# A fused S4D, attention and feed-forward kernel: ScalarE's order and TensorE's filler products in the chunk phase

**Trace summary.** The page is one execution under the profiler, slowest core; times in us unless marked ns, Lnnn a source line. Parts: engine busy times, 40 slices in busy tenths (PEclk is TensorE's granted clock), DMA queues, the critical chain, the costliest instruction groups (busy, mean ns, idle before and its releaser), DMA issues.

```text
span 209.1 us, 4087 instructions; the slowest of 8 cores (208.0 to 209.1 us)
## 1 busy us (share of the span) xinstructions
PE 180.6 (86%) x1451; PEld 155.2 (74%) x1451; DVE 133.5 (64%) x401; ACT 140.8 (67%) x343; POOL 148.1 (71%) x127
## 2 busy tenths in 40 slices
PE   0095029976999999999999999999999999999995
PEld 0041025965998889997999998998877788888894
DVE  3999989877388790143456677787964463872511
ACT  6999987999787452736888599689769308630000
POOL 4000899999999999992749979998997954850000
PEclk9999856999799999999999999999999999999999
DMA  6980500000396033900399941820792014000202
GB/s 124 299 296 2 177 24 0 3 0 5 99 277 229 0 84 134 364 25 0 100 259 318 329 205 25 281 103 2 229 300 83 3 25 176 2 3 0 100 3 100
DMA packets 4628, 25.02 MB, mean 120 GB/s; under 512 B 640, under 2 KB 1024, under 8 KB 2048
## 3 DMA queue, kind: packets, MB, share of 16 engines
q1 hardware_dynamic: 4608, 24.76, 36.7%
HBM read 23.71 MB, written 1.05 MB: 118 GB/s over the span
## 4 chain that ended last, share of the span: by engine, by line
PE 76%; DVE 13%; ACT 6%; issue 2%; DMA 1%; DVEq 0%; ACTq 0%
PE banks L974 33%; PE banks L1038 11%; PE banks L1078 11%; PE banks L699 3%; PE banks L1002 3%; PE banks L993 3%; ACT h L607 2%; PE banks L1020 2%; PE banks L719 2%; PE banks L1059 2%; PE banks L1010 1%; PE banks L693 1%; PE banks L1095 1%; DVE banks L461 1%; DMA s_pack<-pack 1%
## 5 line engine op out<-in xcount | busy, mean ns | idle before, releaser
L179 POOL TENSOR_TENSOR w_low<-w_raw,w_high 128x512 fp32r<-128x512 f32 x72 | 97.4, 1392 | 13.7 <-ACT w_high L164 13.7
L164 ACT CAST w_high<-w_raw 128x2048 fp32r<-128x2048 f32 x20 | 37.7, 1897 | 0.6 <-DMA w_raw<-weights 0.6
L379 POOL TENSOR_TENSOR s_w<-s_g,s_e 128x512 f32<-128x512 f32 x16 | 21.9, 1390 | 17.9 <-DVE s_g L506 17.9
L974 PE MATMUL banks<-x_high,w_low 128*128 128x256 f32 x128 | 33.0, 294 | 0.0
L974 PE MATMUL banks<-x_high,w_high 128*128 128x256 f32 x128 | 31.4, 282 | 0.0
L1187 ACT ACTIVATE at_scores<-at_scores,at_minima 128x128 f32<-128x128 f32 x64 | 24.8, 389 | 5.9 <-DVE at_minima L1290 5.9
L719 PE MATMUL banks<-s_w,s_v 128*64 128x64 f32 x256 | 16.3, 288 | 10.9 <-DVE s_v L515 10.9
L974 PEld LDWEIGHTS banks<-x_high,w_low 128*128 128x128 f32 x128 | 24.3, 190 | 1.4 <-issue 1.2
L719 PEld LDWEIGHTS banks<-s_w,s_v 128*64 128x64 f32 x256 | 15.5, 211 | 13.1 <-issue 11.8
L974 PEld LDWEIGHTS banks<-x_high,w_high 128*128 128x128 f32 x128 | 24.4, 191 | 0.1
L974 PE MATMUL banks<-x_low,w_high 128*128 128x256 f32 x128 | 17.9, 282 | 0.0
(11 more groups left out here) (206 smaller groups left out, 415.7 us busy)
## 6 DMA issues: line engine op xcount, KB each, us to landing
w_raw<-weights SPq DMA_DIRECT2D x20, 1024.0 KB, 8.4
out<-ff_result SPq DMA_DIRECT2D x3, 256.0 KB, 2.1
ff_lora_a_gate<-la_gate SPq DMA_DIRECT2D x1, 544.0 KB, 8.2
at_out_b<-out_b SPq DMA_DIRECT2D x1, 512.0 KB, 4.1
ff_base_b<-base_b SPq DMA_DIRECT2D x1, 512.0 KB, 5.1
ff_lora_b<-lora_bt SPq DMA_DIRECT2D x1, 512.0 KB, 8.9
s_pack<-pack SPq DMA_DIRECT2D x1, 448.0 KB, 4.9
out<-ff_result SPq DMA_DIRECT2D x2, 128.0 KB, 1.8
```

What stands on the lines that cost most here:

```text
L164: nc.scalar.copy(M.high[k][:, :], M.raw[k][:, :]).then_inc(S.w_high, 1)
L179: ins = nc.gpsimd.tensor_tensor(out=M.low[k][:, piece], in0=M.raw[k][:, piece], in1=M.high[k][:, piece].bitcast(F32), op=ALU.subtract)
L379: ins = ptt(out=w[:, r, :, :, :], in0=spread(G[:, :, chunk(k)].rearrange("p c s -> p s c"), 3, NA), in1=spread(E[:, :, chunk(k)].rearrange ...
L974: ins = nc.tensor.matmul(*operands, start=(m == 0), stop=(m == ALL3 - 1))
```

**Timings so far.**

| what | value |
|---|---|
| time, median of 3 runs | 210.79 us (210.79 to 211.21) |
| the profiled execution's own time | 210.8 us |
| its span, slowest core (core 4) | 209.1 us (other cores 208.0 to 208.7) |
| busy share of the span: TensorE / VectorE / ScalarE / GpSimd | 86% / 64% / 67% / 71% |
| share of the chain that ended last: TensorE / VectorE / ScalarE | 76% / 13% / 6% |
| TensorE idle before the products of chunk 0 | 10.06 us |
| the second pair of swap products (starts at 32.77 us) | 2.87 us |
| granted TensorE clock, 24 to 30 / 30 to 34 / 38 to 50 us | 0.53 / 0.50 / 1.00 |

**Task.**

```python
def _s4d_kernel(log_dt, C, B, inv_A_real, A_imag, L):   # C is the input x, C.shape = (16, 128, 64, 2)
    dt = jnp.exp(log_dt)
    A = -jnp.exp(inv_A_real) + 1j * A_imag
    dtA = A * dt[:, None]
    Cc = Bc[None, :, :] * Cc * (jnp.exp(dtA) - 1.0) / A
    V = jnp.exp(dtA[:, :, None] * jnp.arange(L))         # L = 1024
    return 2.0 * jnp.einsum('chn,hnl->chl', Cc, V).real  # (16, 128, 1024)

def _layernorm(x, axis=-1, eps=1e-05):
    m = jnp.mean(x, axis=axis, keepdims=True)
    v = jnp.var(x, axis=axis, keepdims=True)
    return (x - m) / jnp.sqrt(v + eps)

h = _L0_tok_ref(...)                                     # the layer above
h = h + _L0_attn_ref(_layernorm(h), w_qkv, b_qkv, w_out, b_out)
h = h + _L0_ffn_ref(_layernorm(h), gate_w, base_w, base_b, lora_A, lora_B)
```

**Modification.** On ScalarE the cast of weight unit 1 moves from between the sines of chunks 6 and 7 to behind the first half's root, and the cast of unit 2 to behind the copies of chunk 7. On TensorE two constant products of 512 columns, and 2 short ones of 128 columns, come ahead of the products of chunk 0, after a wait for ScalarE's last decay factor. Further short ones: 3 ahead of chunk 4, 5 ahead of the first average, 4 ahead of the average of the squares, 3 ahead of chunk 6 and 4 ahead of chunk 7. Their results are overwritten.

```diff
-IDLE_PRODUCTS = 0
         rounds(7)
         sines(6)
-        weight_high(nc, act, M, S, 1)
         sines(7)
         nc.scalar.activation(M.spare[:, :], M.phase[:, 0:1], ACT.Sqrt)
         square(0)
         leave(4, 2)
         root(0)
-        weight_high(nc, act, M, S, 2)
+        weight_high(nc, act, M, S, 1)
         leave(6, 1)
         leave(7, 1)
+        weight_high(nc, act, M, S, 2)
         weight_high(nc, act, M, S, 3)
         square(1)
...
+        def short_products(k, n):
+
+            free_bank(k)
+            for m in range(n):
+                nc.tensor.matmul(banks[:, OUT_BANK[k % 4], 0:P], M.mean_w[:, :], M.mean_w[:, :], start=True, stop=True)
...
         pe.wait_ge(e2_ready, 1)
-        if IDLE_PRODUCTS:
-            pe.wait_ge(decayed, 1)
-        for n in range(IDLE_PRODUCTS):
-            constant_product(OUT_BANK[0])
+        pe.wait_ge(decayed, 1)
+        constant_product(OUT_BANK[0])
+        constant_product(OUT_BANK[0])
+        short_products(0, 2)
         products(0)
         swap_halves(1)
         for k in range(1, 5):
+            if k == 4:
+                short_products(4, 3)
             products(k)
+        short_products(5, 5)
         pe.wait_ge(freed, 4)
         pe.wait_ge(summed, NCH)
         average(M.H, 0, mean_at, averaged)
         products(5)
+        short_products(6, 4)
         pe.wait_ge(squared, 1)
         average(M.sq, 0, var_at, varied)
-        if IDLE_PRODUCTS:
-            free_bank(6)
-            constant_product(OUT_BANK[6 % 4])
+        short_products(6, 3)
         products(6)
-        if IDLE_PRODUCTS:
-            constant_product(OUT_BANK[7 % 4])
+        short_products(7, 4)
         products(7)
```

**Predicted.** From about 38 us the chunk phase was taken as a chain of ScalarE and TensorE. 0.6 us from the phase's end and about 0.4 us from the early filler gave 1.0 us off: 209.8 us, range 208.5 to 210.8.

**Outcome.** About level: a run takes 0.29% less time than it did.

| | before | after |
|---|---|---|
| time, median of 19 runs | 211.09 us | 210.48 us |
| ratio, 95% interval | | 0.9971 (0.9965 to 0.9978) |
| the profiled execution's own time | 210.8 us | 210.5 us |
| its span, slowest core | 209.1 us (core 4) | 208.8 us (core 6) |
| spans of all cores over 18 executions: median / median of the fastest core / of the slowest | 208.7 / 207.7 / 209.4 us | 208.3 / 208.0 / 208.7 us |

The kernel is faster by 0.29%, about 0.6 us. One execution of the kernel after (226.28 us) and, beside the experiments, one of the kernel before (232.31 us) ran with a lower granted clock on one die and are left out of the ratio and of the last line. That line (of before, it is from the executions beside the experiments) is worth a second look: the slowest core gained 0.7 us, the fastest lost 0.3 us.

What follows compares the result with a forecast made beforehand.

Steps and rivals of the forecast that it cites:

- the sum: TensorE from 49.48 us: short products, the average at 2.05 us, chunks 6 and 7, ending at 58.3 us, 0.6 us earlier.
- The moved casts came in time: ScalarE's moved weight casts should still come before TensorE wants them, with little to spare for unit 3.
- The early filler: Warm clock shortens the second swap (2.87 us), ScalarE runs some 0.5 us ahead, first average begins earlier: about 0.4 us more.
- The prediction's reason for the wait: Ahead of the squares, TensorE waits 1.90 us; the cast of unit 1 holds ScalarE for 1.90 us.
- The rival: Behind chunk 5 the clock drops despite filler: short products 0.45 us each, average 3.58 us, kernel about 214 us; slower: 0.10.
- The prediction's other limit: At the phase's end, GpSimd's last factor, done at 54.01 us, allows an end near 56.1 us: gain at most 2.8 us.
- gains at the phase's end carry through: Behind the chunk phase the projections keep TensorE busy to the end, so the phase's gain should largely last.

**Why the prediction was half right.**

**What decided the time.** The whole change gained 0.6 us where 1.0 us had been forecast, because its own filler (short constant products that keep TensorE's clock up) stands on the path to the phase's end and takes back most of what the moved casts and the held clock give. The squares of the first half stand behind two paths of nearly equal length: ScalarE's own queue with the 1.9 us weight cast in it, and TensorE's average of `h`, which at half clock takes 3.4 to 3.8 us instead of 2.0. Taking away one leaves the other. With the casts moved alone the kernel took 210.92 us (ratio 0.9990, interval 0.9975 to 1.0006): in the profiled execution three of eight cores kept the slow average, and the slowest core counts. With the filler products alone it took 211.01 us (0.9998, 0.9988 to 1.0007), as the cast still held the squares at 50.30 us; with both 210.48 us (0.9971, 0.9965 to 0.9978). Together they bring the squares 1.45 us forward, to 48.85 us. Then comes the filler on TensorE: without the three ahead of chunk 6 and the four ahead of chunk 7 the kernel took 209.40 us (0.9920, 0.9904 to 0.9936). Those seven alone cost 1.08 us, nearly twice what the whole change gains.

**The end of the phase: the sum came out, in part by luck.** The prediction summed filler, average and chunks from the end of chunk 5 and got 58.3 us for the end of chunk 7; it came at 58.26 us. It put the average of the squares at full clock and a short product at 0.25 us; the average took 1.95 us, and the eleven short products behind chunk 5, from their start to that of what follows, 0.99 + 0.76 + 1.09 = 2.84 us in place of 2.75 us. The luck is in the comparison: the wait of 1.90 us and the squares' average of 3.58 us that the sum takes away stood on one core of eight, and the core of the trace after had started 0.22 us later. The moved casts came in time, as forecast: from 39.3 us to 206 us the chain of the kernel after runs through TensorE with no wait over 0.05 us.

**The early filler: this step failed.** The prediction added 0.4 us for the filler ahead of chunk 0: the second swap would run at full clock, ScalarE would run ahead, and the first average would begin slightly earlier. The first two held: the swap took 1.99 us instead of 2.87, ScalarE's copy of it started at 35.01 us instead of 35.67, and its copies into `h`, for which the average waits, were done at 44.87 us instead of 45.37. But the average began at 45.61 us, against 45.42 us before. Counted from each core's first input that is 42.12 against 42.15 us: the term measured 0.03 us in place of 0.4 us. Core 4 before, ScalarE:

```profile
3.27 0.31 ACT L624 ACTIVATE s_minus_ar<-s_pack 128x128 f32<-128x128 f32 x1 [0.97 <-DMA s_pack<-pack]
...
42.91 2.46 ACT L607 COPY h<-banks 64x256 f32<-64x256 f32 x4
```

Core 6 after, ScalarE, TensorE (the swap and chunk 4), and GpSimd's factor for chunk 4:

```profile
3.49 0.31 ACT L623 ACTIVATE s_minus_ar<-s_pack 128x128 f32<-128x128 f32 x1 [1.19 <-DMA s_pack<-pack]
...
42.35 2.52 ACT L606 COPY h<-banks 64x256 f32<-64x256 f32 x4
...
32.98 1.99 PE L692 MATMUL banks<-s_e,swap 128*128 128x512 f32 x4 [0.37 <-DVE s_e L471]
...
42.36 2.10 PE L724 MATMUL banks<-s_w,s_v 128*64 128x64 f32 x32
...
40.99 1.27 POOL L381 TENSOR_TENSOR s_w<-s_w 128x512 f32<-128x512 f32 x1
```

Chunk 4 can't start before GpSimd's factor, done at 42.26 us, whatever ScalarE does, and behind it five short products hold TensorE from 44.39 us until the average begins, 0.74 us after ScalarE was done. With the filler ahead of chunk 0 alone chunk 4 waited 0.98 us for that factor, and the average began at 44.82 us. The prediction had counted the eleven short products behind chunk 5 and not the eight ahead of it. So of the 1.0 us forecast 0.6 us is the part from the phase's end, and the 0.4 us never came. (The forecast time of 209.8 us lies lower still against the result, as it was counted from 210.79 us, the median of three runs; that of 19 is 211.09 us.)

**One core was read for eight.** The rows behind the prediction are those of the slowest core of one execution. There the average of `h` ran at full clock and that of the squares at half. On the other seven cores of the same execution it was the other way round, and the wait ahead of the squares was about 0.45 us, not 1.90. The prediction's reason for the wait, the cast, holds on core 4 but on the others is only one of two. It made no large error in the sum, since the time is the slowest core's, but it hid what the filler does: before, which average loses the clock changes from core to core, and after, none does. From the first input to the first projection the eight cores took 54.03 to 55.53 us before and 54.55 to 54.70 us after. Over 18 executions the slowest core went from 209.4 to 208.7 us while the fastest went from 207.7 to 208.0 us. The change trades a little time on good cores for the bad ones.

**The rival.** The slower case, about 214 us with the clock down in spite of the filler, showed on no core: the average of the squares takes 1.95 us on all eight, and the granted clock of the profiled core is 1.00 between 49 and 59 us where it was 0.50 from 52 to 55 us.

**The bound.** The prediction's other limit, 2.8 us if nothing stood on the path but GpSimd's last factor, was all but reached without the seven short products behind the squares' average: the projections started at 56.40 us instead of 58.19 us with the whole change, 0.1 us from where GpSimd's end puts them. Behind the phase not all of it lasts, though: GpSimd's low parts of weights, which do not move, hold the projections until 72.43 us, and 1.2 us of 1.8 us are left at the first scores. That gains at the phase's end carry through was right for the 0.6 us of the whole change (0.5 us are left at the last step of the chain, 206.06 against 206.55 us) and no longer so for 1.8 us.

The Trainium skill, page "TensorE: Matmul & The Clock Gate", section "What's actually happening", says that activity releases TensorE's throttle and that how many matmuls run cold differs from run to run of the same kernel. The traces agree: with the filler from 26.04 us on, the granted clock of the profiled core rose between 31 and 32 us, and before the change only between 34 and 35 us. They show the second point between cores of one execution too: with the casts moved alone the same eight products took 2.05 us on core 5 and 3.68 us on core 3.

**What to carry to other kernels.**

When one instruction waits at the end of two paths of like length, test each cure alone and both together: either alone may show nothing. Filler that holds TensorE's clock is free only inside a wait that remains; count every filler product between the last wait and the end at its full length, and again after each other cure has shortened the waits. On a program of eight cores read the same rows on all of them before a cause is named, as the one that the profile shows may be the exception, and count each core's times from its own first input before two traces are compared.

**What the runs showed of the hardware.**

- Before the change the granted clock fell from 1.00 to 0.50 at about 51.6 us on the profiled core, behind a TensorE gap of 1.90 us; on the other seven cores it fell earlier, between 42 and 47 us, with no gap of more than 0.81 us among the chunks' small products. The cores that lost it there were, before and with the casts moved alone, those on which the second swap had run slowest (2.90 us and more, against 2.87 us and less). Why is open: with the filler ahead of chunk 0 alone the swap took 1.98 us on all cores, and the average of `h` still 3.78 us on one core and 2.58 us on another.
- A chunk's products take the same time at either clock: 2.09 us at 30.29 us with 0.50 granted, 2.08 us at 47.40 us with 1.00. The low clock cost time in the averages (3.58 against 2.05 us), the swap (2.87 against 1.99 us) and the first projections (3.05 against 2.12 us), so what it costs depends on what happens to run while it lasts.
- The first input arrived at different times from core to core, and the whole program behind it moved with it: ScalarE's first operation on it began between 2.95 us (a core with the filler alone) and 4.12 us (a core with the casts moved alone). In the trace after the change the three cores with the longest spans, 208.6 to 208.8 us, are the three on which it began latest (3.49 to 3.56 us); on the other five, at 208.1 to 208.2 us, it began at 2.97 to 3.27 us.
